# A fused gated-delta attention and expert layer: the opening's loads, clears and slot fill in another order and on other engines

**Trace summary.** The page is one execution under the profiler, slowest core; times in us unless marked ns, Lnnn a source line. Parts: engine busy times, 40 slices in busy tenths (PEclk is TensorE's granted clock), DMA queues, the critical chain, the costliest instruction groups (busy, mean ns, idle before and its releaser), DMA issues. The chain is left out here.

```text
span 2048.7 us, 46328 instructions
## 1 busy us (share of the span) xinstructions
PE 1442.6 (70%) x18216; PEld 889.8 (43%) x18216; DVE 1272.4 (62%) x3344; ACT 629.5 (31%) x1348; POOL 361.9 (18%) x514
## 2 busy tenths in 40 slices
PE   1202778777877687779776887788778877885585
PEld 0100336434643365336542563356324643562565
DVE  1701686478656955786567666776577657643664
ACT  1102412531234133422342225222521243122464
POOL 2000101300141014001310032002300140020232
PEclk9555799979987998789989998799878987997798
DMA  2199100010001000101001000000010001002223
GB/s 73 57 329 275 23 18 6 7 27 16 8 18 28 16 7 18 25 3 22 18 7 21 19 20 8 21 19 8 19 23 19 10 12 22 19 15 98 60 71 116
DMA packets 130107, 81.98 MB, mean 40 GB/s; under 512 B 77153, under 2 KB 120481, under 8 KB 129890
## 3 DMA queue, kind: packets, MB, share of 16 engines
q1 hardware_dynamic: 93410, 36.14, 7.0%
q10 hardware_dynamic: 33024, 33.82, 5.5%
q0 software_dynamic: 3456, 8.95, 1.4%
HBM read 27.73 MB, written 51.15 MB: 39 GB/s over the span
## 5 line engine op out<-in xcount | busy, mean ns | idle before, releaser
L766 POOL COPY kx<-kend_t 32x256 f32<-32x256 f32 x256 | 114.4, 447 | 863.5 <-PE ps L1264 846.6
L1645 DVE SCALAR_TENSOR_TENSOR state<-state,gam,ps 128x128 f32<-128x128 f32 x512 | 137.5, 341 | 66.0 <-PE ps L1264 66.0
L1201 PE MATMUL ps<-wv,ident 128*128 128x512 f32 x320 | 171.1, 667 | 9.8 <-DVEq L1578 9.7
L1455 DVE TENSOR_TENSOR kq_leaf<-kq,eleaf 128x1024 f32<-128x1024 f32 x32 | 40.1, 1253 | 211.1 <-ACT dleaf L881 111.1
L1597 DVE TENSOR_TENSOR nv<-ps,nrm 128x512 f32<-128x512 f32 x64 | 44.2, 691 | 180.5 <-PE ps L1136 177.5
L1059 PE MATMUL ps<-yt,headind 128*16 128x512 f32 x128 | 85.1, 802 | 95.1 <-ACT yt L854 86.0
L1264 PE MATMUL ps<-w,kx 128*64 128x128 f32 x2048 | 127.1, 277 | 0.0
L1567 DVE TENSOR_TENSOR nv<-kq,kq_blk 128x31 f32<-128x31 f32 (+15 forms) x248 | 115.5, 466 | 14.8 <-ACT mem L816 8.9
L1264 PEld LDWEIGHTS ps<-w,kx 128*64 128x64 f32 x2048 | 111.7, 138 | 12.9 <-issue 12.9
L1201 PEld LDWEIGHTS ps<-wv,ident 128*128 128x128 f32 x320 | 66.1, 216 | 94.2 <-issue 78.0
L1097 PE MATMUL ps<-kq_pair 64*32 64x32 f32 x2048 | 60.8, 220 | 61.3 <-DVE ab L1502 55.5
(11 more groups left out here) (312 smaller groups left out, 3239.8 us busy)
## 6 DMA issues: line engine op xcount, KB each, us to landing
slot_d<-row ACTq DMA_DIRECT2D x16, 2064.0 KB, 19.5
xin<-slot_d SPq DMA_DIRECT2D x39, 129.0 KB, 2.1
a_d<-kq_pair SPq DMA_DIRECT2D x8, 512.0 KB, 2.6
kq_blk<-a_d SPq DMA_DIRECT2D x32, 128.0 KB, 3.4
u_d<-kq SPq DMA_DIRECT2D x8, 512.0 KB, 2.6
ub<-u_d SPq DMA_DIRECT2D x128, 32.0 KB, 1.9
wall<-in_w SPq DMA_DIRECT2D x8, 512.0 KB, 7.5
xt<-in_xT POOLq DMA_DIRECT2D x8, 256.0 KB, 3.3
```

The lines of the kernel that those rows point to most:

```text
L766: m = pool.tensor_copy(kx[part, :, b4, :], kend_t[part, g, 2 * q:2 * q + 2, :])
L1201: pe.matmul(bw.t[:, :], ident[:, :], wv[:, 0:512], start=True, stop=True)
L1645: k = dve.scalar_tensor_tensor(out=state[:, hp, b, :], in0=state[:, hp, b, :], scalar=gam[:, hp, b:b + 1], in1=bd[j].t[:, DV * x:DV * x + ...
```

**Starting point.**

| | before |
|---|---|
| time, median of 3 runs | 2050.86 us |
| time of the profiled execution | 2050.59 us |
| its span | 2048.7 us |
| TensorE busy / its granted clock | 1442.6 us (70%) / 0.854 |
| VectorE busy | 1272.4 us (62%) |
| ScalarE busy | 629.5 us (31%) |
| GpSimd busy | 361.9 us (18%) |
| GpSimd subtraction of 128x512 (`dleaf` and its like), one | 1036 ns |
| queue q10 (ScalarE's), the slot fill | 33024 packets, 33.82 MB |

**Computes.**

```python
def attn(x):                                  # 8 heads, keys of 64, values of 128
    h = silu(causal_conv4(rms(x, w_norm_in), conv_w) + conv_b)
    q, k, v = heads(h @ wq), heads(h @ wk), heads(h @ wv)      # q, k normalized
    sd = h @ w_spike;  ab = silu(h @ w_au + b_au) @ w_ad + b_ad;  bb = h @ w_beta + b_beta
    for t in range(256):                      # scan over time, state s (64 x 128) a head
        mem = 0.9 * mem + sd[t];  spike = mem > 1;  mem = mem - spike
        alpha = sigmoid(ab[t] + alpha_spike * spike)           # 1 if no spike in the head
        beta = sigmoid(bb[t] + sum(spike * beta_spike))        # 0 if no spike in the head
        s = s * alpha;  s = s + beta * outer(k[t], v[t] - k[t] @ s);  y[t] = q[t] @ s
    y = x + (rms(y, w_hn) @ w_out) * sigmoid(silu(x @ w_u1 + b_u1) @ w_u2 + b_u2)
    return y + silu(rms(y, w_ffn) @ w_ff1) * (rms(y, w_ffn) @ w_ff3) @ w_ff2

def experts(x):                               # 8 experts of 512, one chosen a token
    e = argmax(x @ centroids.T);  gate = sigmoid(x @ centroids[e])
    return x + gate * (relu(layernorm_e(x) @ w1[e].T + b1[e]) @ w2[e].T + b2[e])

x = layernorm(x + attn(x));  out = layernorm(x + experts(x))
```

**Change tried.** The bias `bbeta` is loaded as rows of 8 numbers (one DMA) and spread over the groups when it is added; before, four DMAs spread it, in pieces of 2 numbers. GpSimd issues the load of x of chunk 0 first of all. The three constants of the convolution are loaded first and have their own semaphore, as have the first four small clears (`s_basic`), the empty rows (`empty_made`) and the big clears (`s_cleared`). VectorE makes its constants after the convolution of chunk 0. SyncE issues the 16 DMAs of the slot fill behind the constant loads. The clears of `state`, `ub` and `kx` go from GpSimd to ScalarE, behind `drives`. The scaling of `wout`, `bu1`, `wf2` and `bu2` goes from VectorE's `late` to GpSimd, ahead of its `body`.

```diff
--- before.py
+++ after.py
@@ -461,7 +461,7 @@
     w_hn = sb("w_hn", [P, H])
     wau = sb("wau", [P, R])
     wbeta = sb("wbeta", [P, H])
-    bbeta = sb("bbeta", [P, HP, NG, 2])
+    bbeta = sb("bbeta", [P, HP, 2])
     wnorm, convw, convb = sb("wnorm", [P, 1]), sb("convw", [P, 4]), sb("convb", [P, 1])
     bau = sb("bau", [R, 1])
     aspike, bspike = sb("aspike", [P, HP]), sb("bspike", [P, HP])
@@ -553,6 +553,9 @@
     passed_pe, passed_pool, passed_sp, passed_dve = (sem(f"passed_{n}") for n in ("pe", "pool", "sp", "dve"))
     s_late, s_wout = sem("late_const_loaded"), sem("wout_folded")
     s_const, s_zero = sem("const_loaded"), sem("constants_made")
+    s_conv, s_basic, s_cleared = sem("conv_const_loaded"), sem("first_constants_made"), sem("big_buffers_cleared")
+    empty_made = sem("empty_rows_made")
+    conv_scaled = sem("conv_scaled")
     x_loaded = sig("x_loaded", 16)
     xsq_ready, rstd_ready = sig("xsq_ready", 1), sig("rstd_ready", 1)
     halo_ready, hn_ready, conv_step = sig("halo_ready", 1), sig("hn_ready", 1), sig("conv_step", 4)
@@ -580,21 +583,21 @@
     yr_ready = sig("yr_ready", NG)
     ones_made = sem("ones_made")

+    conv_loads = [(wnorm[:, :], a["w_norm_in"].unsqueeze(1)), (convw[:, :], a["conv_w"]),
+                  (convb[:, :], a["conv_b"].unsqueeze(1))]
     loads = [
-        (wnorm[:, :], a["w_norm_in"].unsqueeze(1)), (convw[:, :], a["conv_w"]), (convb[:, :], a["conv_b"].unsqueeze(1)),
         (wau[:, :], a["w_au"]), (wsd[:, :], a["w_spike"]), (bau[:, :], a["b_au"].unsqueeze(1)),
         (sumblk_f, a["sumblk"]), (bspike[:, :], a["beta_spike"]), (aspike[:, :], a["alpha_spike"]),
         (wad[0:R, :], a["w_ad"]), (wad[R:R + 1, :], a["b_ad"].unsqueeze(0)), (wbeta[:, :], a["w_beta"]),
+        (bbeta[:, :, :].rearrange("p a h -> p (a h)"), a["b_beta"].unsqueeze(0).broadcast_to([P, H])),
     ]
-    for g in range(NG):
-        loads.append((bbeta[:, :, g, :], a["b_beta"].rearrange("(p h) -> p h", h=2).unsqueeze(0).broadcast_to([P, HP, 2])))
     late_loads = hd.loads(a) + [
         (wk[:, :], a["wk"]), (wq[:, :], a["wq"]), (headind[:, :, :, :], a["headind"]), (ident[:, :], a["ident"]),
         (leafmask[:, :, :], a["leafmask"]), (rowmask[:, :], a["rowmask"]), (eye[:, :], a["eye"]), (wv[:, :], a["wv"]),
         (wout[:, :, :], a["w_out"]), (w_hn[:, :], a["w_hn"]),
     ]
-    n_const, n_late = 16 * len(loads), 16 * len(late_loads)
-    n_made = 24
+    n_conv, n_const, n_late = 16 * len(conv_loads), 16 * len(loads), 16 * len(late_loads)
+    n_made = 13

     def quad(t, g, q):

@@ -621,10 +624,19 @@

     @block.sync
     def _(sp_e):
+        for dst, src in conv_loads:
+            sp_e.dma_start(dst, src).then_inc(s_conv, 16)
         for dst, src in loads:
             sp_e.dma_start(dst, src).then_inc(s_const, 16)
         for dst, src in late_loads:
             sp_e.dma_start(dst, src).then_inc(s_late, 16)
+
+        sp_e.wait_ge(empty_made, 2)
+        tiles = E * NT32 // ZFILL
+        for n, part in enumerate(slot_d.rearrange("(n r p) d -> n p r d", n=ZFILL, p=P)):
+            first_row = empty[:, tiles * n:tiles * n + RW]
+            rows = bass.AP(first_row.tensor, first_row.offset, [first_row.ap[0], [1, tiles], [1, RW]])
+            sp_e.dma_start(part, rows).then_inc(zeroed, 16)

         def settle(c):

@@ -673,24 +685,22 @@

     @block.gpsimd
     def _(pool):
+        pool.dma_start(xt[:, :], a["xT"][0]).then_inc(x_loaded.sem, 16)
         for b in front_banks + main_banks + [hd.a, hd.b, hd.rows, hd.ranks]:
             pool.sem_inc(b.drained.sem, 1)
-        pool.memset(hn[:, :, :], 0.0).then_inc(s_zero, 1)
-        pool.memset(state[:, :, :, :], 0.0).then_inc(s_zero, 1)
-        pool.memset(carry[:, :], 0.0).then_inc(s_zero, 1)
-        pool.memset(kx[:, :, :, :], 0.0).then_inc(s_zero, 1)
-        pool.memset(ub[:, :, :, :], 0.0).then_inc(s_zero, 1)
+        pool.memset(hn[:, :, :], 0.0).then_inc(s_basic, 1)
+        pool.memset(carry[:, :], 0.0).then_inc(s_basic, 1)
+        pool.memset(meanw[:, :], 1.0 / D).then_inc(s_basic, 1)
+        pool.memset(eps_t[:, :], EPS).then_inc(s_basic, 1)
+        pool.memset(empty[:, 0:ROW_ID], 0.0).then_inc(empty_made, 1)
+        pool.iota(empty[:, ROW_ID:].bitcast(I32), [[P, E * NT32]], base=NTOK, channel_multiplier=1).then_inc(empty_made, 1)
         pool.memset(hd.ones[:, :], 1.0).then_inc(ones_made, 1)
         pool.memset(hd.sum_b[:, :, :], 0.0).then_inc(s_zero, 1)
         pool.memset(hd.slot[:, :], 0).then_inc(s_zero, 1)
         pool.memset(hd.ln_eps_t[:, :], LN_EPS).then_inc(s_zero, 1)
         pool.iota(hd.region[:, :], [[SLOTS, E]], base=0, channel_multiplier=0,
                   allow_small_or_imprecise_dtypes=True).then_inc(s_zero, 1)
-        pool.memset(meanw[:, :], 1.0 / D).then_inc(s_zero, 1)
-        pool.memset(eps_t[:, :], EPS).then_inc(s_zero, 1)
         pool.memset(tiny_t[:, :], TINY).then_inc(s_zero, 1)
-        pool.memset(empty[:, 0:ROW_ID], 0.0).then_inc(s_zero, 1)
-        pool.iota(empty[:, ROW_ID:].bitcast(I32), [[P, E * NT32]], base=NTOK, channel_multiplier=1).then_inc(s_zero, 1)
         pool.iota(hd.next_id[:, :], [[P, NG]], base=0, channel_multiplier=1,
                   allow_small_or_imprecise_dtypes=True).then_inc(s_zero, 1)
         pool.memset(step0[:, :, 1:CH], 1.0).then_inc(s_zero, 1)
@@ -755,6 +765,8 @@
                     pool.wait_ge(bp.drained.sem, bp.emptied(c, f"kend{HP - 1}"))

                     pool.wait_ge(tu_cleared.sem, tu_cleared.at(c, 1))
+                    if not later(c):
+                        pool.wait_ge(s_cleared, 3)
                 for j in range(2):
                     if i:
                         pool.wait_ge(bd[j].full.sem, bd[j].filled(c, f"d{i - 1}"))
@@ -771,15 +783,19 @@
                 head_on_pool(pool, last, room, "scatter", lambda: settle(c))

         pool.wait_ge(s_zero, n_made)
+        pool.wait_ge(empty_made, 2)
         pool.indirect_dma_start(hd.unused_d, bass.IndirectOffsetOnAxis(hd.slot[:, 0:1], 0), empty[:, 0:D],
                                 None).then_inc(hd.scattered.sem, 16)
-        iterations(pool, load_x, body)
+        pool.wait_ge(s_late, n_late)
+        pool.tensor_tensor(wout[:, :, :], wout[:, :, :], w_hn[:, :].unsqueeze(2).broadcast_to([P, H, D]),
+                           ALU.mult).then_inc(s_wout, 1)
+        pool.tensor_scalar(hd.bu1[:, :], hd.bu1[:, :], 0.5, None, ALU.mult).then_inc(s_wout, 1)
+        pool.tensor_scalar(hd.wf2[:, :, :], hd.wf2[:, :, :], 0.5, None, ALU.mult).then_inc(s_wout, 1)
+        pool.tensor_scalar(hd.bu2[:, :], hd.bu2[:, :], 0.5, None, ALU.mult).then_inc(s_wout, 1)
+        iterations(pool, lambda c: None, body)

     @block.scalar
     def _(act):
-        act.wait_ge(s_const, n_const)
-        act.activation(sumblk[:, :], sumblk_f, ACT.Copy).then_inc(s_zero, 1)
-        act.wait_ge(s_zero, n_made)
         load_exp_log_table(nc, act)

         def square_x(f):
@@ -962,27 +978,28 @@

         def first(c):
             square_x(c)
+            act.wait_ge(s_basic, 4)
             rsqrt_x(c)
+            act.wait_ge(s_const, n_const)
+            act.activation(sumblk[:, :], sumblk_f, ACT.Copy).then_inc(s_zero, 1)
+            act.wait_ge(s_zero, n_made)
             tokens(c)
             drives(c)
             load_exp_log_table(nc, act)
+            zero = lambda n: step0[:, 0, 0:1].broadcast_to([P, n])
+            act.activation(state[:, :, :, :].rearrange("p a b v -> p (a b v)"), zero(HP * NB * DV),
+                           ACT.Copy).then_inc(s_cleared, 1)
+            act.activation(ub[:, :, :, :].rearrange("p a h v -> p (a h v)"), zero(2 * 8 * P),
+                           ACT.Copy).then_inc(s_cleared, 1)
+            act.activation(kx[:, :, :, :].rearrange("p a b v -> p (a b v)"), zero(2 * GB * P),
+                           ACT.Copy).then_inc(s_cleared, 1)
             for step in range(STEPS):
                 decays(c, step)

-        def late():
-
-            tiles = E * NT32 // ZFILL
-            for n, part in enumerate(slot_d.rearrange("(n r p) d -> n p r d", n=ZFILL, p=P)):
-                first_row = empty[:, tiles * n:tiles * n + RW]
-                rows = bass.AP(first_row.tensor, first_row.offset, [first_row.ap[0], [1, tiles], [1, RW]])
-                act.dma_start(part, rows).then_inc(zeroed, 16)
-
-        iterations(act, first, body, lambda c: turned(c, NG - 1), late)
+        iterations(act, first, body, lambda c: turned(c, NG - 1))

     @block.tensor
     def _(pe):
-        pe.wait_ge(s_const, n_const)
-        pe.wait_ge(s_zero, n_made)

         def settle(c):

@@ -1273,12 +1290,16 @@
             pe.sem_clear(row_step)

         def first(c):
+            pe.wait_ge(s_basic, 4)
             mean_square(c)
+            pe.wait_ge(s_const, n_const)
+            pe.wait_ge(s_zero, n_made)
             tokens(c)
             for step in range(STEPS):
                 decays(c, step)

         def late():
+            pe.wait_ge(s_cleared, 3)
```

(80 more changed lines are left out.)

**Estimate beforehand.** Chunk 0 has nothing to overlap with, so each microsecond its chain gains should reach the end unless something else becomes last. 84 + 30 - 2 = 112 us; 2050.9 - 112 = 1939 us, range 1927 to 1954 us.

**Outcome.** New time over old: 0.9459, so faster.

| | before | changed |
|---|---|---|
| median of 5 runs | 2051.0 us | 1943.12 us (1918.96 to 1948.61) |
| ratio, 95% interval | | 0.9459 [0.9416, 0.9502] |
| profiled execution | 2050.59 us | 1918.96 us, the shortest of the five |
| its span, granted clock of TensorE | 2048.7 us, 0.854 | 1917.2 us, 0.882 |
| ScalarE busy | 629.5 us | 637.5 us |

The changed kernel is 5.4% faster. The profiled execution flatters it by 24 us, so the places of events are taken from it and the time from the runs.

What follows compares the result with a forecast made beforehand.

Steps and rivals of the forecast that it cites:

- both large terms: In chunk 0: ScalarE's wait while issuing the slot fill, 84 us to gain, and the late start of the kernel, 30 us.
- the charge for the fill's traffic: In chunk 0: 2 us taken off the gain for the slot fill in SyncE's queue and slower loads under it.
- The main cause: ScalarE's 92.2 us wait at the slot fill's issue goes with SyncE issuing; less some 8 us of others' work, 84 us.
- the queue was full: At the slot fill's issue, ScalarE waits for the queue to take descriptors; the fill moves some 330 GB/s until about 200 us.
- The opening: Before the first tanh: bias as one load of rows and early x start it near 16.5, not 46.66 us; 30 us.
- The step that failed: Store of a_d, just behind the fill in SyncE's queue, comes 114 us earlier, at 129 us; 2 us charged.
- The clears on ScalarE: ScalarE's clears, about 10 us, fall into its idle time under the recurrence.

**Why the prediction was right, and where it erred.**

The prediction was 1939 us (1927 to 1954), and the changed kernel took 1943.12 us, and 1937.57 and 1938.78 us in two more sets of runs. The direction and both large terms were right; the charge for the fill's traffic was too small: 112 us were forecast in all, and at the first store of chunk 0 it is 103 to 108 us.

**The main cause.** ScalarE no longer stands at the issue of the slot fill. Before, it issued 16 DMAs of 2 MB each and stood there from 92.71 to 185.09 us, and the others got no further meanwhile than the first projections, running sums and subtractions of chunk 0. That its last bytes landed at 198.4 us, 13 us behind the last issue, fits the prediction's reading that the queue was full. The prediction counted 84 of these 92 us, leaving 8 for running sums and subtractions that must now be waited for. The profile has 82.5 us and a wait of 9.6 us for those subtractions. Moving the fill alone, on the kernel before, brought 73.4 us; with the fill alone put back on ScalarE in the changed kernel, ScalarE stood for 93.5 us again and the kernel took 2007.89 us.

**The opening.** Predicted 30 us, measured 30.2: the tanh of the first front starts at 16.45 in place of 46.66 us. It was said that the four bias loads, in pieces of 2 numbers, held the queues at 1 GB/s; with only these put back the constants landed at 29.9 in place of 9.5 us and the tanh started 16.8 us later. The other 13.4 us are there with the slow bias too, and go with x loaded first and norm and convolution ahead of the constants. In the time the four runs with the bias loads put back (1944.82 us, ratio 0.953) don't resolve the 16.8 us. With everything but the fill moved the kernel was 36.0 us faster than before.

**The step that failed.** "I charge 2 us for this and slower loads under the fill", with the store of a_d put at 129 us, 114 us earlier than before. It came at 140.51, 134.95 and 135.03 us in three profiles: 103 to 108 us earlier. The fill was charged for standing ahead of the store in the queue and for slower loads, and it was not the queue: SyncE had issued the last piece of the fill by 122.8 us, its last bytes landed at 136.3 us (11 us later than predicted; 130.3 and 129.3 us in two more profiles), and the store was issued 4.3 us behind that; in a version in which the queue had been empty for 23 us (the copies below) the store was as late. What it cost is pauses of TensorE while DMA engines are occupied. The 2 us charged are 8 to 14 us in the changed kernel, by the first column against its 54.6 us with no fill in the stretch:

| kernel | from ScalarE's first body instruction to the store | TensorE's pauses with cause "issue" over 0.9 us in it |
|---|---|---|
| before | 57.9 us | 3.0 us |
| changed, fill back on ScalarE | 56.4 us | 1.3 us |
| changed, three profiles | 68.2, 62.5, 62.3 us | 16.0, 11.3, 11.3 us |
| changed, fill in three parts | 54.6 us | none (one of 0.8 us) |
| changed, no fill until behind the store | 56.8 us | 1.6 us |
| the same, and five copies of x in HBM in place of the fill's middle | 65.7 us | 14.5 us |

Splitting the fill so that none runs in this stretch takes the long pauses away; copies that touch nothing the kernel uses bring them back. That DMA traffic makes them is shown.

What TensorE waits for can be read from the DMA packets in the traces: its instructions. The page of the profile after has a queue for them:

```profile
q8 instruction: 158, 2.59, 0.6%
```

158 packets of 2.59 MB are 16.4 KB each. In the stretch from ScalarE's first body instruction to the store only six of them come, and each of the four pauses ends behind one (the other two come without a pause):

| TensorE's pause in the changed kernel, us | the last packet of q8 ahead of its end, us | from landing to the next matmul |
|---|---|---|
| 86.28 to 90.93 | 88.42 to 89.53 | 1.4 us |
| 101.67 to 104.25 | 101.74 to 102.93 | 1.3 us |
| 114.60 to 117.73 | 115.19 to 116.35 | 1.4 us |
| 127.21 to 132.82 | 130.26 to 131.43 | 1.4 us |

So it is with every pause of the table above: all 21 of them, in seven profiles, end 1.2 to 1.6 us after such a packet landed. The packet itself takes 0.9 to 1.5 us with traffic and without. What the traffic changes is its start: in the profiles with fill or copies under way it starts from 0.5 us before TensorE stops to 4.1 us after, with the engines free or the traffic just ending 0.8 to 1.5 us before. The Trainium skill, Runtime: NRT & Kernel Launch, section Instruction fetch mechanics, says that an engine's sequencer streams its code by its own DMA queue in blocks of 16 KiB and that the cost is mostly hidden; the size and the queue agree with the trace, and these pauses are where it is not hidden. The last three pauses with the copies (1.4, 1.6 and 2.0 us) are of the short kind that free engines have too (1.3 to 1.7 us in the kernel before and in the changed one with the fill back on ScalarE or behind the store). Why a packet starts late under traffic, whether it queues or is asked for late, these traces don't say. Where the fill ran under TensorE's first pass through the loop's code one pause was 4.6 in place of 2.1 us, also 1.4 us behind such a packet, and cost nothing.

**Why the sum still held.** The predicted 112 us are 103 to 108 at the store; the time fell by 107.9, 106.4 and 101.0 us in the three sets of runs. Behind the store the same kernel took 1776.7, 1804.5 and 1791.0 us, with granted clocks of 0.90, 0.88 and 0.89 in that part, and the one before 1805.7 us with 0.88. TensorE was busy there for 1353.6, 1379.3 and 1368.1 us, and for 1381.7 us before; what is left of the part is 423 to 425 us in all four. So the 29 us that the first profile was shorter behind the store are TensorE's clock and are not put to the change. Why one execution is granted more than another stays open.

**Parts that brought little.** The clears on ScalarE fell into its idle time as predicted; back on GpSimd the kernel took 1932.67 us, no worse than 1937.57 to 1943.12 us. With the weight scaling back on VectorE its first product came 4.4 us later, and the time (1934.35 us) moved by nothing that can be measured.

**A better version.** The changed kernel with 9 pieces of the fill in the opening, 4 behind the loads of na and 3 behind those of ub took 1921.51 us against 1937.57 us of the changed kernel on the same chip (ratios to before 0.9392 and 0.9471). With the spikes split behind the silu as well it took 1919.73 us, where the changed kernel took 1938.78 us. 7 to 8 us of either are seen at the store. The other 9 to 11 us go with a higher granted clock (a mean of 0.876 over the six executions of either, against 0.870 and 0.871); why is not explained.

**What to carry to other kernels.**

An engine with compute on the critical chain should not issue large DMAs: look for a DMA row of tens of microseconds on its queue and for a wait with cause "issue" behind it, here 92 us, and give the issue to an engine that has nothing else to do. Count what other engines did ahead under such a wait before booking all of it as gain (here 10 of 92 us). Then place the traffic itself: a bulk fill is free under a recurrence of few instructions (with none there the store came at 130.4 us, with 9 of 16 pieces there at 128.0 us), and costs TensorE pauses of 2 to 6 us under dense small matmuls, whose code arrives late: look for pauses with cause "issue" and for a packet of the instruction queue just ahead of their ends.

**What the runs showed of the hardware.**

- TensorE pauses where its next 16.4 KB of code land late: 21 pauses of 1.3 to 6.6 us in seven profiles ended 1.2 to 1.6 us behind a packet of the instruction queue. DMA engines full of unrelated traffic make them long: up to 6.60 us in one pause under plain copies from HBM to HBM, at most 1.7 us in that stretch with no such traffic, and 2.0 us behind the end of the copies.
- Four loads of 4 KB in pieces of 8 bytes (512 pieces each, 2048 in all) kept the queue at 1 GB/s for 16 us and landed at 29.9 us; one load with 128 pieces of 32 bytes was there by 9.5 us. The packets under 512 bytes in the first 42 us were 4817 against 2898.
- A 128x4 operation of VectorE took 5.92 us, and 0.17 us without GpSimd's clears: it started under a 6.92 us clear of 128x8192 (to 10.12 us) and ended at 11.03 us, with the clear of 128x1024 behind it (10.06 to 11.00 us). The Trainium skill, SBUF — State Buffer, section Terms, says that the two engines share a pair of ports by an exclusive lock held for a whole instruction, so that the loser blocks in full; the trace agrees for this operation, here with VectorE as the loser through two clears. A 128x512 operation with three inputs ran at its usual 0.75 us wholly under the next clear.
- The same 2 MB pieces, in packets of 1 KB, held the issuing engine for 92.3 us on ScalarE and for 98.3 to 105.6 us on SyncE, 5.8 to 6.6 us a piece, about as long as their bytes took. Behind a free queue four pieces took 16.1 us, three 9.4 us. Five copies of 2 MB in packets of 64 KB, issued behind nine such pieces, held SyncE for 9.56 us, while their last bytes landed 36 us later. So it is not the bytes alone that hold the issuer. With the fill alone moved, the load of x issued behind its start was used 3.9 us later.
